# Layer 2 loads a stored mask, VectorE adds two heads' row terms, and spare products stand in every fourth tile

### Which function is being tuned?

```python
def _L2_gnn_ref(x, adj, W, a):
    N, IN_F, OUT_F, H = (4096, 128, 32, 4)
    Wx = (x @ W).reshape(N, H, OUT_F)
    a_src, a_dst = (a[:, :OUT_F], a[:, OUT_F:])
    e_src = jnp.einsum('nhf,hf->nh', Wx, a_src)
    e_dst = jnp.einsum('nhf,hf->nh', Wx, a_dst)
    e = jax.nn.leaky_relu(e_src[:, None, :] + e_dst[None, :, :], 0.2)
    e = jnp.where((adj == 0)[:, :, None], -jnp.inf, e)
    alpha = jax.nn.softmax(e, axis=1)
    out = jnp.einsum('ijh,jhf->ihf', alpha, Wx)
    return out.reshape(N, H * OUT_F)
# each layer: h = maximum(layernorm(x), 0); x = x + layer(h, adj)
```

### What does the change do?

Layer 1's mask is now zero where the adjacency is not, and -2^100 where it is zero; each tile of it (128 x 4096 bf16) is stored to memory by the queue that loads the adjacency. The rare path for other adjacency values does the same (left out below). Layer 2 no longer loads the adjacency and no longer makes a mask: it loads the stored tiles into two buffers. VectorE adds the row terms of heads 1 and 3, ScalarE those of heads 0 and 2. The spare 512-column products number four in place of six and stand before head 1 of tiles 0, 2, 6, 10, and so on to 30, in place of tile 0 alone. `settled` only adds to a counter.

```diff
@@ -19,7 +19,7 @@
 LN_EPS = 1e-5
 SLOPE = 0.2
 BEHIND = 2
-WARM = 6
+WARM = 4
 PART = 32
 GT = 8
 NG = T // GT
@@ -32,7 +32,7 @@
 SEG = 64
 NSEG = N // SEG
 BAD_OVER = 0
-MASKED = -1e30
+MASKED = -2.0 ** 100
 
 
 def split_slots():
@@ -117,6 +117,7 @@
     kv_dram = nc.dram_tensor("kv_rows", [N + SEG, KV], F32, kind="Internal").ap()
     l_dram = nc.dram_tensor("l_rows", [N, D], F32, kind="Internal").ap()
     agg_dram = nc.dram_tensor("agg_rows", [N + 2 * P, D], F32, kind="Internal").ap()
+    mask_dram = nc.dram_tensor("masks", [N, N], BF16, kind="Internal").ap()
     rkey_dram = nc.dram_tensor("rank_keys", [P, GT], F32, kind="Internal").ap()
     with ExitStack() as ctx:
         def sem(name):
@@ -254,8 +255,7 @@
         zp.close()
         z1.close()
         z2 = ExitStack()
-        adj2 = sb("adj2", [P, N], I32, z2)
-        mask2 = sb("mask2", [P, N], BF16, z2)
+        mask2 = [sb(f"mask2_{i}", [P, N], BF16, z2) for i in range(2)]
         Z2 = [sb(f"Z2_{i}", [P, N], F32, z2) for i in range(2)]
         P2b = sb("P2b", [P, N], F32, z2)
         dbc = sb("dbc", [P, HEADS, N], F32, z2)
@@ -291,6 +291,11 @@
 
         def adj_tile(t):
             return adj_v[t, :, :] if isinstance(t, int) else adj_v[bass.ds(t, 1), :, :].rearrange("a p j -> (a p) j")
+
+        mask_v = mask_dram.rearrange("(t p) j -> t p j", p=P)
+
+        def mask_tile(t):
+            return mask_v[t, :, :] if isinstance(t, int) else mask_v[bass.ds(t, 1), :, :].rearrange("a p j -> (a p) j")
 
         block = ctx.enter_context(nc.Block())
 
@@ -1103,7 +1108,7 @@
             tile(T // 2 - 1, 1, True)
 
 
-        L1 = layer_sems(1, TAIL + " adj0 adj1 mask w_in hs_ready s_ready z_ready zmax leaky own rcp")
+        L1 = layer_sems(1, TAIL + " adj0 adj1 stored0 stored1 mask w_in hs_ready s_ready z_ready zmax leaky own rcp")
         NEG1 = -9e15
 
         def l1_sync(y):
@@ -1125,13 +1130,22 @@
                 for p in range(2):
                     t = 2 * u + p
                     y.wait_ge(L1["mask"], t - 1)
+                    settled(y)
                     y.dma_start(adj1[p][:, :], adj_tile(t)).then_inc(L1[f"adj{p}"], 16)
+                    y.dma_start(mask_tile(t - 2), mask1[p][:, :]).then_inc(L1[f"stored{p}"], 16)
+            for p in range(2):
+                y.wait_ge(L1["mask"], T - 1 + p)
+                y.dma_start(mask_tile(T - 2 + p), mask1[p][:, :]).then_inc(L1[f"stored{p}"], 16)
+            for p in range(2):
+                y.wait_ge(L1[f"stored{p}"], 16 * (T // 2))
 
         def l1_vector(v):
             def mask(u, p):
 
                 v.wait_ge(L1[f"adj{p}"], 16 * (u + 1))
-                v.tensor_scalar(mask1[p][:, :], adj1[p][:, :], 1.0, NEG1, ALU.not_equal, ALU.mult)\
+                if not below(u, 1):
+                    v.wait_ge(L1[f"stored{p}"], 16 * u)
+                v.tensor_scalar(mask1[p][:, :], adj1[p][:, :], 0.0, MASKED, ALU.is_equal, ALU.mult)\
                  .then_inc(L1["mask"], 1)
 
             def scores(u, p):
...
...
@@ -1323,17 +1344,23 @@
             v.sem_inc(layer_done[1], 1)
 
 
-        L2 = layer_sems(2, TAIL + " adj mask w_in wmade d_ready d_outV d_outA z_in own zmax leaky rcp scaled "
+        L2 = layer_sems(2, TAIL + " mask0 mask1 w_in wmade d_ready d_outV d_outA z_in own zmax leaky rcp scaled "
                         "z_own nan")
         P2 = [P2b, cols]
+        BY_VECTOR = (1, 3)
+        BY_SCALAR = tuple(h for h in range(HEADS) if h not in BY_VECTOR)
         scaled = hrow
 
         def l2_sync(y):
             y.wait_ge(layer_done[1], 1)
-            y.dma_start(adj2[:, :], adj_tile(0)).then_inc(L2["adj"], 16)
-            with y.Fori(1, T) as t:
-                y.wait_ge(L2["mask"], t)
-                y.dma_start(adj2[:, :], adj_tile(t)).then_inc(L2["adj"], 16)
+            for p in range(2):
+                y.dma_start(mask2[p][:, :], mask_tile(p)).then_inc(L2[f"mask{p}"], 16)
+            with y.Fori(1, T // 2) as u:
+                for p in range(2):
+                    t = 2 * u + p
+                    y.wait_ge(L2["zmax"], HEADS * (t - 1))
+                    settled(y)
+                    y.dma_start(mask2[p][:, :], mask_tile(t)).then_inc(L2[f"mask{p}"], 16)
 
         def by_scalar(k):
 
@@ -1369,32 +1396,28 @@
                     v.tensor_copy(dbc[:, h, (k % GROUPS) * 512:(k % GROUPS + 1) * 512], pX[k % 4][:, :])\
                      .then_inc(L2["d_outV"], 1)
 
-            def mask(t):
-                v.wait_ge(L2["adj"], 16 * (t + 1))
-                v.tensor_scalar(mask2[:, :], adj2[:, :], 0.0, MASKED, ALU.is_equal, ALU.mult)\
-                 .then_inc(L2["mask"], 1)
-
             def leaky(t, h):
 
                 seq, p = HEADS * t + h, h % 2
-                if h == HEADS - 1:
-                    v.wait_ge(L2["p_ready"], seq - 1)
+                if h in BY_VECTOR:
+                    if not below(seq, 2):
+                        v.wait_ge(L2["p_ready"], seq - 1)
                     v.tensor_scalar(Z2[p][:, :], dbc[:, h, :], si[:, t, h:h + 1], None, ALU.add)\
                      .then_inc(L2["z_own"], 1)
-                    v.wait_ge(L2["z_own"], t + 1)
+                    v.wait_ge(L2["z_own"], len(BY_VECTOR) * t + BY_VECTOR.index(h) + 1)
                 else:
-                    v.wait_ge(L2["z_in"], (HEADS - 1) * t + h + 1)
+                    v.wait_ge(L2["z_in"], len(BY_SCALAR) * t + BY_SCALAR.index(h) + 1)
                 v.scalar_tensor_tensor(Z2[p][:, :], Z2[p][:, :], SLOPE, Z2[p][:, :], ALU.mult, ALU.max)\
                  .then_inc(L2["own"], 1)
 
-            def masked(t, h):
+            def masked(t, h, u, q):
 
                 seq, p = HEADS * t + h, h % 2
                 if h == 0:
-                    v.wait_ge(L2["mask"], t + 1)
+                    v.wait_ge(L2[f"mask{q}"], 16 * (u + 1))
                 v.wait_ge(L2["own"], seq + 1)
                 settled(v)
-                v.tensor_tensor_reduce(Z2[p][:, :], Z2[p][:, :], mask2[:, :], 1.0, -3e38, ALU.add, ALU.max,
+                v.tensor_tensor_reduce(Z2[p][:, :], Z2[p][:, :], mask2[q][:, :], 1.0, -3e38, ALU.add, ALU.max,
                                        zm2[p][:, :]).then_inc(L2["zmax"], 1)
                 v.wait_ge(L2["zmax"], seq + 1)
                 v.tensor_scalar(nm2[p][:, :], zm2[p][:, :], -1.0, None, ALU.mult).then_inc(L2["leaky"], 1)
@@ -1418,21 +1441,18 @@
                 last = last and p == 1
                 for h in range(HEADS):
                     nxt = (t, h + 2) if h < HEADS - 2 else None if last else (t + 1, h - 2)
-                    if h == HEADS - 2 and not last:
-                        mask(t + 1)
                     if nxt:
                         leaky(*nxt)
-                        masked(*nxt)
+                        masked(*nxt, *((u, p) if h < HEADS - 2 else (u + p, 1 - p)))
                     if h == 2 and not below(t, 1):
                         finish(t - 1, 1 - p)
             spread(0)
-            mask(0)
             spread(1)
             leaky(0, 0)
-            masked(0, 0)
+            masked(0, 0, 0, 0)
             spread(3)
             leaky(0, 1)
-            masked(0, 1)
+            masked(0, 1, 0, 0)
             peeled_pairs(v, tile)
             finish(T - 1, 1)
 
@@ -1486,13 +1506,15 @@
                     tail_evac(a, L2, HEADS * t + h, 1)
                     if not (last and h > 0) and h > 0:
                         a.wait_ge(L2["p_ready"], HEADS * t + h + 2)
-                        sums(t + 1, h - 1)
+                        if h - 1 in BY_SCALAR:
+                            sums(t + 1, h - 1)
             a.wait_ge(prep_sems[2]["w_out"], T)
             for h in range(2):
                 spread(h)
                 a.wait_ge(L2["d_outV"], GROUPS // 2 * (h + 1))
                 a.wait_ge(L2["d_outA"], GROUPS // 2 * (h + 1))
-                sums(0, h)
+                if h in BY_SCALAR:
+                    sums(0, h)
             spread(2)
             exps(0, 0, 0)
             a.wait_ge(L2["d_outV"], HEADS * GROUPS // 2)
@@ -1509,14 +1531,14 @@
                 e.matmul(pX[k % 4][:, :], wrep[:, k // GROUPS, :], cols[:, (k % GROUPS) * 512:(k % GROUPS + 1) * 512],
                          start=True, stop=True).then_inc(L2["d_ready"], 1)
 
-            def tile(u, p, last):
+            def tile(u, p, last, dense=False):
                 t = 2 * u + p
                 last = last and p == 1
                 if not below(t, 2):
                     e.wait_ge(L2["o_read"], t - 1)
                 for h in range(HEADS):
                     f = slice(h * HD, (h + 1) * HD)
-                    if below(t, 1) and h == 1:
+                    if dense and h == 1:
                         for k in range(WARM):
                             e.matmul(pS[k % 2][:, :], ident[:, :], rows[:, 0:4, :].rearrange("p t d -> p (t d)"),
                                      start=True, stop=True)
@@ -1526,7 +1548,15 @@
             e.wait_ge(L2["d_outV"], HEADS * GROUPS // 2)
```

(19 more changed lines are left out.)

### What does the profiler show before the change?

The page is one execution under the profiler, slowest core; times in us unless marked ns, Lnnn a source line. Parts: engine busy times, 40 slices in busy tenths (PEclk is TensorE's granted clock), DMA queues, the critical chain, the costliest instruction groups (busy, mean ns, idle before and its releaser), DMA issues.

```text
span 5346.9 us, 64991 instructions
## 1 busy us (share of the span) xinstructions
PE 4632.9 (87%) x24366; PEld 3934.5 (74%) x24366; DVE 2946.9 (55%) x4854; ACT 2447.0 (46%) x2740; POOL 1252.0 (23%) x1341
## 2 busy tenths in 40 slices
PE   3677778778777749999899999999999999999879
PEld 1455555555555526666699999999999999999856
DVE  5456456545735466666587555555555455555354
ACT  2143133023001037777587555555555555555455
POOL 0677777777677600000000000000000000000000
PEclk7687787787788869999897555555555555555589
DMA  6465466456454322223010000000000000000066
GB/s 237 111 224 194 128 198 209 141 178 215 125 132 148 103 93 105 101 107 110 32 48 32 32 32 17 32 32 17 32 32 17 32 32 32 17 32 16 20 257 242
DMA packets 103537, 521.00 MB, mean 97 GB/s; under 512 B 26960, under 2 KB 40272, under 8 KB 82800
## 3 DMA queue, kind: packets, MB, share of 16 engines
q0 software_dynamic: 65088, 233.39, 15.2%
q1 hardware_dynamic: 38192, 283.87, 14.6%
HBM read 506.40 MB, written 10.77 MB: 97 GB/s over the span
## 4 chain that ended last, share of the span: by engine, by line
PE 58%; ACT 3%; issue 2%; DVE 1%; ACTq 0%; DVEq 0%
PE pO L1524 26%; PE pX L1047 17%; PE pS L1233 5%; PE pO L1083 4%; PE pO L1641 3%; PE pXb L1630 1%; ACT pT_ring L1079 1%; ACT Z L1462 1%; PE pX L1509 0%; PE prep_W L438 0%; ACT cols L1473 0%; ACT P2b L1473 0%; ACT hs L1190 0%; PE prep_T L428 0%; DVE Z L1613 0%
## 5 line engine op out<-in xcount | busy, mean ns | idle before, releaser
L1524 PEld LDWEIGHTS pO<-rows,pT_ring 128*128 128x128 f32 x8192 | 1768.2, 317 | 19.9 <-ACT pT_ring L1079 14.6
L1524 PE MATMUL pO<-rows,pT_ring 128*128 128x32 f32 x8192 | 1706.0, 370 | 9.6 <-ACT pT_ring L1079 7.7
L791 POOL DMA_INDIRECT ring<-kv_rows,idx x1216 | 1154.5, 949 | 383.5 <-issue 364.4
L1079 ACT COPY pT_ring<-pX 128x512 f32<-128x512 f32 x1280 | 732.7, 595 | 1093.9 <-PE pX L1047 1079.7
L1387 DVE SCALAR_TENSOR_TENSOR Z<-Z 128x4096 f32<-128x4096 f32 x128 | 566.3, 4424 | 971.9 <-ACT Z L1462 970.8
L680 ACT ACTIVATE kl<-pK 128x1024 f32<-128x1024 f32 (+3 forms) x168 | 157.4, 940 | 1163.8 <-PE pK L722 1163.8
L719 PE MATMUL pK<-ident,lrow 128*128 128x512 f32 (+1 forms) x624 | 405.4, 738 | 285.9 <-DMA ring<-kv_rows,idx 285.4
L1397 DVE CUSTOM_DVE_ANT_0 Z<-Z,mask 128x4096 f32<-128x4096 f32 x128 | 566.4, 4425 | 24.3 <-DVE Z L1387 24.1
L1047 PE MATMUL pX<-ident,cols 128*128 128x128 f32 x2048 | 532.7, 412 | 0.0
L1047 PE MATMUL pX<-ident,P2b 128*128 128x128 f32 x2048 | 530.1, 411 | 0.8 <-DVE dbc L1369 0.8
L722 PEld LDWEIGHTS pK<-ident,ring 128*128 128x128 f32 x2432 | 383.4, 224 | 191.6 <-issue 190.7
(11 more groups left out here) (177 smaller groups left out, 4779.6 us busy)
## 6 DMA issues: line engine op xcount, KB each, us to landing
adj<-in_adj_dram SPq DMA_DIRECT2D x96, 2048.0 KB, 8.0
pre_adj<-in_adj_dram SPq DMA_DIRECT2D x25, 2048.0 KB, 8.9
ring<-kv_rows,idx POOLq DMA_INDIRECT x1216, 2.8
first_adj<-in_adj_dram SPq DMA_DIRECT2D x4, 2048.0 KB, 16.9
adj_tile<-in_adj_dram SPq DMA_DIRECT2D x3, 2048.0 KB, 17.2
kv_rows<-kvs SPq DMA_DIRECT2D x64, 65.0 KB, 2.1
l_rows<-kvs SPq DMA_DIRECT2D x32, 64.0 KB, 1.8
rkeys<-rank_keys SPq DMA_DIRECT2D x4, 512.0 KB, 4.3
```

The lines of the kernel that those rows point to most:

```text
L791: g.indirect_dma_start(out=out, out_offset=None, in_=rows_of, in_offset=bass.IndirectOffsetOnAxis(ap=index, axis=0))\
L1079: a.copy(pT_ring[:, at:at + 512], pX[g % 4][:, :]).then_inc(L["evac"], 1)
L1524: lambda j, pT: e.matmul(pO[p][:, f], pT, rows[:, j, f], start=(j == 0), stop=(j == T - 1)), h == HEADS - 1)
```

### How fast was the old version?

| what | value |
|---|---|
| time, median of 3 runs | 5347.15 us (5346.21 to 5347.54) |
| profiled execution: its own time; its span | 5348.67 us; 5346.9 us |
| granted TensorE clock, mean over the span | 0.698 of full speed |
| TensorE busy (matmul) | 4632.9 us, 87% of the span |
| VectorE busy; ScalarE busy | 2946.9 us (55%); 2447.0 us (46%) |
| chain that ended last, largest parts | TensorE line 1524 26%, line 1047 17% |
| layer 2's tile loop in the trace | from about 2672 to about 5066 us |
| products of line 1524; turns of line 1047 in layer 2 | 8192; 4096 (256 and 128 in a tile) |

### What was predicted before the run?

It took TensorE at half clock to bound layer 2, with VectorE the bound after the change. Saving 983 us, less at most 38 us for spare products and 30 us for clock falls, gave about 4420 us, range 4340 to 4700.

### Faster or slower?

Change in run time: -17.1%.

The changed kernel takes 4432.65 us (median of 4 runs, 4430.22 to 4434.76), the kernel before 5346.68 us on the same chip. The ratio is 0.829, with a 95% interval of 0.8281 to 0.830: 914 us less.

A forecast was written before the change was run, and what follows sets the result against it.

The forecast's parts named there:

- The main cause: Layer 2: TensorE sets the end and its clock sets TensorE; spare products give the clock a new chance every four tiles.
- The step on why the clock falls: a wait while ScalarE is busy: Layer 2, 2864 to 2868 us: clock fell at a wait with ScalarE busy; 3.81 us less ScalarE work a tile should shorten waits.
- The step on what is saved: 28 slow tiles times 35.1 us: Layer 2 from the clock's fall to the loop's end near 5066 us: 28 slow tiles quickened, 983 us saved.
- The step on the clock's falls: 30 us: Layer 2's loop: some clock falls before the next spare products cost 30 us, an estimate.
- a clock that falls halfway between two bursts: Layer 2: if each fall comes halfway between two groups of spare products, 14 tiles stay slow, near 4870 us.
- the products' 38 us: Layer 2: eight more tiles with eight spare-product records of 0.592 us each cost at most 38 us, part in VectorE's shadow.
- The step on the number of products: fewer than four would have done: Layer 2's start: six spare products began at 2694.2 us, clock rose within 2696 to 2697 us, so fewer than four suffice.
- The step that VectorE becomes the bound: Layer 2: VectorE pays 2.35 us for the row sum, saves the mask's 2.29 us, and bounds at about today's fast pace.
- The step that the DMA stays hidden: The mask's store in layer 1 and the smaller load in layer 2 should stay hidden.

### Why was the prediction right, and where its terms were off?

The prediction said 4420 us, in a range of 4340 to 4700; the time was 4432.65 us.

**The main cause.** In the kernel before, TensorE's clock fell from 1.00 to 0.50 at one wait near 2867 us and never came back in layer 2, though TensorE was busy throughout. The spare products, repeated every four tiles, bring it back each time. The edit that adds them, put into the kernel before with nothing else, took the time from 5342.5 to 4457.6 us, 885 of the 914 us that the whole change gave; it also makes TensorE's loop four tiles long in place of two. With the changed kernel's later products taken out and that loop kept, the time was 5259.6 us, 827 us more, and TensorE ran 1000 us busy at 0.50.

The Trainium skill ("TensorE: Matmul & The Clock Gate", "What's actually happening") says that "the default state is throttled, and activity releases the throttle". The run without the later products bears this out only in part: a TensorE that was busy 999.83 us of 1000 stayed at 0.50, until layer 2 ended.

**The step on why the clock falls: a wait while ScalarE is busy.** This failed. The prediction hoped that a relieved ScalarE would let TensorE wait less at a time. But at the fall in the kernel before, the copy from ScalarE that the product needed had ended 2.34 us before the product began; TensorE was returning to the start of its loop, and that branch took 4.18 us. In the changed kernel the six falls stand at the six returns of the loop (3.34 to 3.84 us each, waits of 1.66 to 2.16 us), and where the last pass leaves the loop, in 0.08 us, the clock stayed at 1.00. With ScalarE's old work and the same products, the waits at the six falls were 1.61 to 1.99 us, so the relief did not shorten them. It only made the short waits for copies fewer: 49 in place of 88 between 2700 and 4140 us. In all six kernels that were profiled, each of the 25 falls in layer 2's loop after the first rise stands at such a return, and no return of that loop at 1.00 passed without a fall. That the return is the cause is read from the traces; no run took a return out.

**The step on what is saved: 28 slow tiles times 35.1 us.** A tile took 78.6 us at 0.50 and 43.5 us at 1.00 in the kernel before, hence 35.1. The number of tiles was right. The fast tile was mis-sized a little: it was taken from the kernel before, 43.5 us, and measured 42.6 us, because the split of the row terms also quickened the fast pace. With head 1's row term put back on ScalarE, a fast tile took 43.5 us again and the kernel 4458.4 us, 26 us more.

**The step on the clock's falls: 30 us.** The prediction added 30 us for falls before the next products, and this was too small. The clock fell six times and was back 20 to 24 us later; over 2941 to 2984 us the mean clock was 0.72, so 0.56 of 43 us, 24 us, ran at half speed, which loses half of that. Summed over the six, 137 us ran at 0.50 and 68 us were lost. That it was not far more is luck: the products stand before head 1 of the tile that begins a pass, so they come one head after the return at which the clock falls. The prediction didn't know of the returns, and its price for a clock that falls halfway between two bursts was 4870 us (its own terms give about 4880). No run moved the products.

**The sum.** The prediction's terms in full, 5347 - 983 + 38 + 30, give 4432 us; it wrote 4420, as part of the products' 38 us was to be hidden behind VectorE, and how much was not worked out. Two errors nearly cancel: 29 us too little saved by the tiles (32 x 0.9), 38 us too little for the falls. So the closeness was luck, though the range held. The measured loop adds up: 32 tiles x 42.6 = 1363, six falls 68, a start at 0.50 of 17 us that loses 9, and 72 records of spare products 43 us busy give 1483 us, against 1480 in the trace (the products' time at 0.50 stands in two of the terms).

**The step on the number of products: fewer than four would have done.** This fell. With two products in place of four, in one run, six of the seven bursts that met a clock of 0.50 brought it back, and one didn't; that one left four tiles at half speed, and the kernel took 4545.8 us, 113 us more. One quick rise in the trace was taken for a rule. With four, all seven brought it back in the profiled execution.

**The step that VectorE becomes the bound.** Not shown. In a fast stretch of 43 us TensorE was busy 42.26 and VectorE 41.28; both are near their limit, and TensorE's waits are short: from 2726 to 2941 us its products waited 3.5 us in all. The chain that ended last runs over TensorE and ScalarE between 2700 and 4100 us and has no row of VectorE, but 38% of it has no named cause.

**The step that the DMA stays hidden.** Right. Layer 1 took no longer with the mask's stores (DMA share 0.44 in place of 0.28 between 1900 and 2560 us). With the row terms split as before, a kernel with the stored mask took 4458.4 us and one without it 4457.6. Whether VectorE could add two heads' row terms and still make the mask in every tile was not tried.

**What stays open.** In the kernels with four spare products in every fourth tile, a rise of the clock was followed by its next fall after 163 to 167 us in every period between two falls, with either split; that is the time from the products to the loop's next return. Whether a loop of TensorE without returns would keep the clock up, with or without the products, was not tried. Why two products sometimes fail is not known.

### What carries over to other kernels?

Read the granted clock by stretches before the busy shares: a TensorE that is 100% busy may be so because it runs at half clock, and then no work taken from the other engines shows in the time (at 0.50 it made 4885 records in 1000 us before, and 4889 with the row term moved off ScalarE and the mask stored). A few products whose result nobody reads can pay back many times over (43 us of them a run; without the later ones it took 827 us more), but only if they are repeated, since one short wait can lose the clock for the rest of a stage. Ask where that wait stands before blaming the engine that the profile names: see when the data it needs was ready, and whether the engine was returning to the start of a loop. Products that bring the clock back belong soon after that place. And how many of them are needed isn't read from one rise; leave a margin.

### What did the runs show of the hardware that was not expected?

- The clock stayed at 0.50 for 2090 us of nearly unbroken work in the kernel with the products in tile 0 alone, until layer 2 was over: the loop's own turns and products didn't bring it back there.
- Two bursts of the same four records and the same 3.62 us, each with TensorE busy at 0.50 ahead of it, had opposite ends: the clock stayed at 0.50 after one, and rose after the other.
- The branch by which TensorE returned to the start of its loop in layer 2 took 3.34 to 3.84 us in the changed kernel and left TensorE idle for 1.66 to 2.16 us at a clock of 1.00; in layers 1 and 3 a return took 0.25 us at most. At 0.50, in the kernel before, the returns of layer 2 left it idle for 0.3 us at most.
- Waits of 1.66 to 2.16 us stood at the six falls of the clock, where waits of 0.24 us, two in most tiles, left it at 1.00. The Trainium skill ("TensorE: Matmul & The Clock Gate", "HAM oscillation — how this bites in real kernels") tells of a clock that falls at waits between groups of matmuls. The traces here agree in that, but with single waits in the middle of a busy stage, shorter than the DMA waits of about 3 to 5 us in that section's example.
